# Attention over a 64x64 image on eight cores: the prologue's order of work on VectorE, GpSimd, TensorE and ScalarE

### Which function is being tuned?

```python
# x: (8, 192, 64, 64) float32; LATENT = 96, N = 4096
t = jnp.einsum('bchw,oc->bohw', x, Wt) + bt[None, :, None, None]
Q, V, K = t[:, :96], t[:, 96:192], t[:, 192:]          # each reshaped to (B, 96, N)
score = jnp.einsum('bcq,bck->bqk', Qf, Kf) / sqrt(96)
index = jax.nn.softmax(score, axis=1)                  # over the queries, for each key
out = jnp.einsum('bcq,bqk->bck', Vf, index).reshape(B, 96, H, W)
out = jnp.einsum('bchw,oc->bohw', out, Wd) + bd[None, :, None, None]
return out + x
```

### Which lines change?

Four moves in the prologue. VectorE computes the bounds of the weights (`weight_bounds`) before its first work on x, not after chunk 1. The low halves of part 1 of chunks 3, 5 and 7 are computed by GpSimd, each behind the low half of part 0 of the same chunk, and have a semaphore of their own; VectorE keeps the other five. TensorE issues `spread_stats` right behind `turn_stats`, ahead of tile q3. ScalarE splits k0 and q0 ahead of its copy of v7 to SBUF.

```diff
--- before.py
+++ after.py
@@ -86,6 +86,8 @@
             (1, 1): ("v", 3), (1, 5): ("v", 4), (1, 9): ("v", 5), (1, 13): ("v", 6), (1, 17): ("v", 7),
             (1, 21): ("k", 5), (2, 5): ("k", 6), (2, 10): ("k", 7)}
     WD_AT = (1, 19)
+
+    POOL_XB = (3, 5, 7)
     FACTOR_AT = (1, 3)
 
 
@@ -204,6 +206,7 @@
         x_hi_done = sem("x_hi_done")
         xa_lo_done = sem("xa_lo_done")
         xb_lo_done = sem("xb_lo_done")
+        xb_pool_done = sem("xb_pool_done")
         x_max_done = sem("x_max_done")
         bound_part = sem("bound_part")
         stat_done = sem("stat_done")
@@ -385,7 +388,12 @@
                     pool.wait_ge(x_ones_set, 1)
                 nc.gpsimd.tensor_tensor(x_lo[:, j, 0, :], x_stage[:, j, 0, :], x_hi[:, j, 0, :], ALU.subtract)\
                     .then_inc(xa_lo_done, 1)
+                if j in POOL_XB:
+                    pool.wait_ge(x_hi_done, 2 * j + 2)
+                    nc.gpsimd.tensor_tensor(x_lo[0:R, j, 1, :], x_stage[0:R, j, 1, :], x_hi[0:R, j, 1, :],
+                                            ALU.subtract).then_inc(xb_pool_done, 1)
             pool.wait_ge(xa_lo_done, CHUNKS)
+            pool.wait_ge(xb_pool_done, len(POOL_XB))
             nc.gpsimd.memset(v_ops[:, :, L:L + 1], 1.0).then_inc(columns_set, 1)
             pool.wait_ge(columns_set, 3)
             nc.gpsimd.memset(q_hi[L:LS, :], 2.0 ** ROW_LOG).then_inc(columns_set, 1)
@@ -517,7 +525,10 @@
                 if first:
                     pe.wait_ge(w_lo_done, 3)
                     pe.wait_ge(x_ones_set, 1)
-                pe.wait_ge(xb_lo_done, i + 1)
+                if i in POOL_XB:
+                    pe.wait_ge(xb_pool_done, POOL_XB.index(i) + 1)
+                else:
+                    pe.wait_ge(xb_lo_done, i + 1 - sum(j < i for j in POOL_XB))
                 nc.tensor.matmul(o, wb_bias[:, s], x_lo[0:RB, i, 1, :], start=False, stop=False)
                 pe.wait_ge(xa_lo_done, i + 1)
                 nc.tensor.matmul(o, wa_hi[:, s], x_lo[:, i, 0, :], start=False, stop=True)\
@@ -670,8 +681,8 @@
             make_tile("q", 2)
             make_tile("v", 6)
             turn_stats()
+            spread_stats()
             make_tile("q", 3)
-            spread_stats()
             make_tile("v", 7)
             max_product(0, 0)
             max_product(0, 1)
@@ -840,11 +851,11 @@
                     split_x(j, part)
                 if j >= 2:
                     v_to_sbuf(j - 2)
-            for i in range(CHUNKS - 2, CHUNKS):
-                v_to_sbuf(i)
+            v_to_sbuf(CHUNKS - 2)
             act.wait_ge(scale_step, HALVES_KNOWN)
             tile_hi("k", 0)
             tile_hi("q", 0)
+            v_to_sbuf(CHUNKS - 1)
             tile_hi("q", 1)
             tile_hi("q", 2)
             turned_v_hi(0)
@@ -1040,16 +1051,14 @@
             dve.wait_ge(bias_rows, 4)
             nc.vector.tensor_tensor(wb_bias[BIAS_LO:RB, :], bias_in[BIAS_LO:RB, :], wb_bias[BIAS_LO:RB, :],
                                     ALU.subtract).then_inc(w_lo_done, 1)
-            for j in range(CHUNKS - 1):
+            weight_bounds()
+            for j in range(CHUNKS):
                 if j == 0:
                     dve.wait_ge(x_ones_set, 1)
-                xb_lo(j)
+                if j not in POOL_XB:
+                    xb_lo(j)
                 x_maximum(j)
-                if j == 1:
-                    weight_bounds()
-            x_maximum(CHUNKS - 1)
             x_all_maximum()
-            xb_lo(CHUNKS - 1)
             find_scales()
             held_lo("k", 0)
             take_max(0, 0)
```

### What did one profiled run look like?

How to read it: one execution, slowest core, us unless ns; L and a number is a source line. 1 busy time by engine, 2 the same in 40 slices (tenths; PEclk the granted TensorE clock), 3 DMA queues, 4 the chain that set the end, 5 groups by cost and what they waited for, 6 DMA issues and landing times.

```text
span 442.8 us, 10474 instructions; the slowest of 8 cores (438.9 to 442.8 us)
## 1 busy us (share of the span) xinstructions
PE 415.6 (94%) x3324; PEld 269.2 (61%) x3324; DVE 364.6 (82%) x626; ACT 316.0 (71%) x608; POOL 64.8 (15%) x66
## 2 busy tenths in 40 slices
PE   3968898999999999999999899999999999999996
PEld 1544455666666666666666566666666566667665
DVE  3967675997889989998999589998999799976655
ACT  4737658777877777767777567767777777768793
POOL 5645654202310010000000010001000000001000
PEclk9988999999999999999999989999999999999997
DMA  7700100000000020002000110002000200011201
GB/s 184 236 5 9 36 1 2 2 0 2 3 1 1 1 74 0 1 1 74 1 0 2 37 38 0 2 1 73 1 2 0 74 2 1 1 36 37 73 2 37
DMA packets 9314, 11.75 MB, mean 27 GB/s; under 512 B 3340, under 2 KB 4334, under 8 KB 9262
## 3 DMA queue, kind: packets, MB, share of 16 engines
q1 hardware_dynamic: 9074, 10.89, 8.9%
q10 hardware_dynamic: 188, 0.19, 0.2%
HBM read 7.81 MB, written 3.15 MB: 25 GB/s over the span
## 4 chain that ended last, share of the span: by engine, by line
PE 75%; DVE 10%; issue 6%; DMA 5%; ACT 1%; SPq 1%; DVEq 0%; ACTq 0%
PE acc_bank L609 25%; PE m_bank L490 12%; PE s_bank L584 11%; PE s_bank L572 10%; PE s_bank L573 10%; DVE part_max L900 4%; DMA k_hi<-max_rows 4%; DMA x_stage<-x_parts 2%; DVE p_lo L1019 2%; DVE x_part_max L922 1%; DVE x_lo L946 1%; DVE y_sb L1015 1%; SPq L339 1%; PE y_bank L645 1%; DVE max_rows L913 0%
## 5 line engine op out<-in xcount | busy, mean ns | idle before, releaser
L809 ACT ACTIVATE p_hi<-s_bank 128x512 f16<-128x512 f32 x255 | 151.7, 595 | 97.2 <-PE s_bank L584 97.1
L1019 DVE TENSOR_TENSOR p_lo<-s_bank,p_hi 128x512 f16<-128x512 f32 x247 | 169.1, 685 | 45.8 <-ACT s_bank L817 44.1
L900 DVE TENSOR_REDUCE part_max<-m_bank 128x1 f32<-128x512 f32 x256 | 170.2, 680 | 13.3 <-PE m_bank L490 12.3
L817 ACT ACTIVATE s_bank<-s_bank 128x512 f32<-128x512 f32 x247 | 147.7, 598 | 0.0
L609 PE MATMUL acc_bank<-v_ops,p_hi 128*128 128x193 f16 x1024 | 146.6, 247 | 0.3 <-issue 0.3
L609 PE MATMUL acc_bank<-v_ops,p_lo 128*128 128x97 f16 x1024 | 140.8, 208 | 0.2 <-DVE p_lo L1019 0.2
L609 PEld LDWEIGHTS acc_bank<-v_ops,p_lo 128*128 128x128 f16 x1024 | 99.1, 98 | 16.2 <-issue 4.8
L609 PEld LDWEIGHTS acc_bank<-v_ops,p_hi 128*128 128x128 f16 x1024 | 100.4, 98 | 13.7 <-issue 1.5
L490 PE MATMUL m_bank<-q_hi,k_hi 96*128 96x512 f16 x256 | 97.4, 383 | 6.3 <-DVE part_max L900 3.8
L584 PE MATMUL s_bank<-k_hi,q_hi 98*128 98x512 f16 x255 | 97.3, 381 | 5.8 <-DMA k_hi<-max_rows 5.8
L572 PE MATMUL s_bank<-k_lo,q_hi 96*128 96x512 f16 x255 | 96.8, 380 | 0.0
(11 more groups left out here) (161 smaller groups left out, 270.6 us busy)
## 6 DMA issues: line engine op xcount, KB each, us to landing
x_stage<-x_parts SPq DMA_DIRECT2D x16, 256.0 KB, 8.0
y_sb<-x SPq DMA_DIRECT2D x8, 384.0 KB, 3.5
y<-y_sb SPq DMA_DIRECT2D x14, 192.0 KB, 2.1
y<-y_sb SPq DMA_DIRECT2D x4, 96.0 KB, 1.8
k_hi<-max_rows SPq DMA_DIRECT2D x18, 1.0 KB, 2.0
w_in<-w_parts SPq DMA_DIRECT2D x1, 144.0 KB, 2.9
w_in<-w_parts ACTq DMA_DIRECT2D x1, 144.0 KB, 3.1
k_hi<-k_hi SPq DMA_DIRECT2D x1, 96.0 KB, 2.1
```

The lines of the kernel that those rows point to most:

```text
L809: nc.scalar.activation(p_hi[:, g % P_RING, :], s, ACT.Exp, bias=P_SHIFT, scale=exp_scale)
L817: nc.scalar.activation(full, s, ACT.Exp, bias=P_SHIFT, scale=exp_scale).then_inc(p_done, 1)
L900: nc.vector.tensor_reduce(part_max[:, kt, qb:qb + 1], m_bank[number % M_RING][:, :], axis=AX.X, op=ALU.max).then_inc(max_taken, 1)
L1019: nc.vector.tensor_tensor(p_lo[:, g % P_RING, :], s_bank[g % S_RING][:, :], p_hi[:, g % P_RING, :], ALU.subtract).then_inc(p_lo_done, 1)
```

### What were the times without the change?

| what | value |
|---|---|
| median of 3 runs (lowest, highest) | 445.12 us (445.07, 461.69) |
| profiled execution, its own time | 444.38 us |
| span of its slowest core (all cores) | 442.8 us (438.9 to 442.8) |
| busy share of TensorE, VectorE, ScalarE, GpSimd | 94%, 82%, 71%, 15% |
| chain that ended last: TensorE, VectorE | 75%, 10% |
| granted clock of TensorE, 0 to 22 us | 1.00 of full speed |
| granted clock, 22 to 33 us | 0.84 |
| granted clock, 33 to 50 us | 0.90 |
| granted clock, 60 to 100 us | 1.00 |
| TensorE busy, 22 to 33 us | 7.42 of 11.00 us |
| VectorE busy, 11 to 22 us | 10.24 of 11.00 us |

### Faster or slower?

Change in run time: +0.81%.

The changed kernel took 448.51 us (median of 4 runs, 448.11 to 449.06) against 445.27 us: the ratio is 1.0081, with a 95% interval from 1.0068 to 1.0093. Some executions ran 4 to 14% longer with the cores of one die at a lower clock (461.69 us for the kernel before); the ratios leave them out and the medians do not, which moves one median by 0.5 us, that of the spread put back (448.13 us with them, 447.65 without), and no other by more than 0.3.

A forecast was written before the change was run, and what follows sets the result against it. The bound was the chain from x through VectorE's low halves and maxima to the scales. Scales 3.4 us earlier, near 27.3, and earlier splits bring 3.2 to 4 us to the main loop: 441.6 us, range 439.3 to 444.2.

The forecast's parts named there:

- fit into its gaps, give or take 0.3 us: GpSimd in the prologue: the extra subtractions find room in its idle gaps, changing the time by at most about 0.3 us.
- The sum: VectorE after chunk 6's split: one low half (about 0.9) and two maxima (2.33) end near 24.1, not 26.85: 2.7 us.
- The removal of 2.45 us: VectorE, 13.11 to 15.60 us: weight bounds leave; with two low halves of 0.68 us or more, 3.9 us less work.
- the 20.83 us on which the sum was built: ScalarE: its split of chunk 6 lasts until 20.83 us, so not all of VectorE's 3.9 us is gained.
- 0.7 us was expected: VectorE's wait for the spread matmul: no longer behind five matmuls of q3, it loses about 0.7 of 1.09 us.
- The two splits ahead of the copy of v7: ScalarE: splits of k0 and q0 no longer wait for v7's copy, started at 31.67, and are done near 28.6.
- The other side: TensorE idles ahead of q3; if that keeps the lower clock for some 30 more matmuls at 0.2 us each, about 448 us.

### Why was the prediction wrong?

**The step that failed.** The prediction let the three extra subtractions on GpSimd "fit into its gaps, give or take 0.3 us", as if the work of one engine did not touch the other's. It does: an instruction of VectorE that meets GpSimd at work can be held until GpSimd is done. In the changed kernel a subtraction of 0.68 us took 3.19 us beside two of GpSimd's subtractions, and a seven-column multiply of 0.23 us took 1.67 us beside a memset, on all eight cores. The sum had 0.9 us for that subtraction and the end of the last maximum near 24.1 us; it ended at 27.83 us on the slowest core, 2.2 us of the difference in the hold, 1.0 us in a later split on ScalarE and 0.5 us between that split's end and VectorE's start. The hold of the multiply, 1.4 us more, had no term. With the three subtractions taken back by VectorE the kernel took 446.3 us, 2.2 us of the 3.2 us loss, though VectorE then had more to do. The sign was already in the trace of the kernel before, here its slowest core, VectorE and then GpSimd:

```profile
23.35 1.25 DVE L946 TENSOR_TENSOR x_lo<-x_stage,x_hi 64x512 fp32r<-64x512 f32 x1
...
27.06 0.68 DVE L946 TENSOR_TENSOR x_lo<-x_stage,x_hi 64x512 fp32r<-64x512 f32 x1
...
28.07 0.23 DVE L960 TENSOR_SCALAR stat_diag<-ident,stat_max 128x7 f32<-128x7 f32 x1
```

```profile
22.75 1.29 POOL L386 TENSOR_TENSOR x_lo<-x_stage,x_hi 128x512 fp32r<-128x512 f32 x1 [1.01 <-ACT x_hi L759]
...
24.53 3.51 POOL L391 MEMSET q_hi<- 2x4096 f16 x1
```

The subtraction of VectorE took 0.93 to 1.25 us in four of its chunks, and the longest of them ran beside the subtraction of GpSimd shown; beside the memset the same subtraction kept its 0.68 us. The memset ended at 28.04 us, 0.03 us before the multiply that makes the diagonal of the statistics started. In the changed kernel GpSimd has three more subtractions ahead of that memset, and it starts at 27.18 us, not 24.53. The prediction saw the spread of durations, put 0.9 us for the one that mattered, and did not ask what was running beside the long ones.

**The main cause.** VectorE's path to the scales is held twice by GpSimd, for 2.5 us at chunk 6 and for 1.4 us at the diagonal. It is this meeting, and not the amount of work that was moved. With the three low halves left on GpSimd, the weight bounds put back behind chunk 1 and the memset of q_hi put off until the scales were known, the kernel took 443.1 us, 0.42% less than the kernel before (interval 0.28% to 0.56%). Neither edit does it alone: against the changed kernel's 448.5 us the late memset gave 447.7 us and the bounds put back 448.05 us. With the bounds back alone the statistics were complete 2.2 us earlier, and a three-column operation then sat 2.7 us beside the memset. With both edits 443.1 us is still 1.5 us above the forecast.

**The bounds of the weights.** The prediction took them off VectorE's path and put nothing for them ahead of x. The removal of 2.45 us from between chunks 1 and 2 was real, but they then kept VectorE until 10.5 us, so that the first low half started at 10.57 instead of 8.46 us and the first tile of TensorE ended 2.1 us later in the mean of the cores. The split of chunk 6 ended at 21.87 us, not at the 20.83 us on which the sum was built. Of this last delay the bounds explain only a part. In the mean of the cores that split ended at 20.86 us before and 22.05 in the changed kernel, and with the bounds put back still at 21.56 us, or 21.82 with the memset late as well; VectorE started the low half of the chunk at 22.40 and 22.93 us there, against 22.56. What their place decided is how VectorE met GpSimd: with the bounds back the low half of chunk 6 took 0.8 us on 14 of 16 cores in two kernels, instead of 3.2 us on all eight. Between the two kernels with a late memset the place of the bounds is worth 4.6 us (447.7 and 443.1 us); between the two with the bounds back the late memset is worth 4.9 us (448.05 and 443.1 us). These two overlap and do not add up, as each edit alone brings under 1 us.

**The spread ahead of q3.** 0.7 us was expected; VectorE's wait from the end of the diagonal to the spread values is 0.82 us after and 0.87 us before in the mean of the cores, since the 1.09 us that the prediction read were those of one core, and five of the eight waited only 0.68 or 0.69 us. With the diagonal held, the move also put q3 and v7 behind it, 4.4 us at 1.2 GHz, and the first maximum came 2.95 us after the scales, not 1.8 us as with the spread put back. That this costs time in the changed kernel was not shown (ratios 1.0081 and 1.0061, intervals overlapping); with the bounds back and the memset late the move was a gain, 443.1 against 444.7 us. Without it, at 444.7 us, the three low halves on GpSimd and the two splits together leave the time where it was before the change (445.1 us, interval of the ratio 0.9981 to 1.0005): no run shows that moving the low halves is worth anything by itself.

**The two splits ahead of the copy of v7.** Right as an order: the split of k0 follows the scales 0.32 us later. In the changed kernel it brought nothing, because the first maximum waited for TensorE to finish v7: the split of q0 ended at 34.27 us, the maximum started at 35.65. No run took this move back, so what it is worth where nothing is held is not shown.

**The other side.** The prediction named one way to a slower kernel, 448 us by the lower clock of TensorE alone. That the number is close to 448.5 is luck. TensorE did idle ahead of q3, for 4.2 of 4.5 us, and the ten matmuls of q3 and v7 did take 0.43 instead of 0.23 us each, which is 2 us and not the 6 us of thirty matmuls; from the first maximum to the sums the changed kernel needed only 0.7 us more than before (23.1 and 22.4 us in the mean of the cores). Nor is the held diagonal alone behind that pace. With the memset late and the diagonal at 0.23 us, TensorE still idled 2.7 of the 3.0 us ahead of the spread, and q3 and v7 took 3.8 to 4.4 us; with the bounds back as well it idled about 1 of 1.3 us, and they took 2.4 us on seven of eight cores.

The page "SBUF — State Buffer" of the Trainium skill, in its section "Who interferes with whom", says that VectorE and GpSimd share a pair of SBUF ports that one of them locks for a whole instruction; that a VectorE instruction with two SBUF inputs contends with a GpSimd instruction that reads SBUF, one in a two-port mode (which a tensor_scalar can enter) with any, and a reduction with none. By that rule the traces agree on each: the subtraction held beside subtractions (3.19 us) and not beside the memset, which reads nothing (0.68 us), the multiply and the three-column mask beside a memset (1.67 and 2.71 us), the maxima at 1.20 us throughout. The same section has the loser blocked until the other's instruction finishes. Here the measurement goes further: the subtraction of chunk 6 waited out two instructions of GpSimd in a row on all eight cores.

What stays open: what decides whether VectorE gets in between two instructions of GpSimd, why the place of the weight bounds changes that, and why the spread ahead of q3 is worth as much as 1.6 us once almost nothing is held. The kernel with the bounds back, the memset late and the three low halves on VectorE was not run.

### What carries over to other kernels?

Before work is moved to GpSimd because it has idle time, lay its timeline beside VectorE's: an instruction of GpSimd can hold an operation on the path for as long as it lasts (here its subtractions held subtractions, and its memset held a multiply and a mask but no subtraction), and a long memset with no hurry belongs where VectorE has nothing urgent. A duration that varies for one and the same instruction may hide a wait; look at what ran beside the long ones before using it as a price. And where one edit moves the trace by 2 us but not the time, look for the next wall behind it before dropping the edit.

### What did the runs show that was not expected?

- A VectorE instruction can lose to GpSimd twice in a row. On all 48 cores of the six profiled kernels with the low halves on GpSimd, the low half of chunk 6 was recorded either as starting 0.12 to 0.14 us before GpSimd's preceding instruction ended, or up to 0.02 us to either side of that end, and then took 3.04 to 3.20 us; or 0.19 to 0.24 us before, and then took 0.79 to 0.83 us; or 1.03 us behind it, 0.21 to 0.23 us before the end of the next one, and then took 2.0 us, until 0.55 us behind the end of the one after that (three cores). So the distance from an end does not decide it alone: some 0.2 us won in one place and lost in the other.
- The hold works both ways: where VectorE got in, the first of GpSimd's two subtractions took 1.8 us instead of 1.3 (back to back, the two took 3.03 us instead of 2.54).
- A memset on two partitions (3.51 us, 4096 elements each) holds a multiply of VectorE on 128 partitions by seven columns until the memset ends; a subtraction of VectorE with two inputs in SBUF, 64 partitions by 512 columns, ran beside the same memset in its usual 0.68 us, on all eight cores of the kernel before.
